# Cross-attention and FFN on one core: first scores by halves, a new order of roundings, and redrawn engine orders

### Which function is being tuned?

```python
# x (4, 256, 256), ctx_2048 (4, 1601, 256), mask (4, 1601), gates (1,)
def _L0_xattn_ref(hidden_states, memory_tokens, memory_mask):
    scores = jnp.einsum('bsd,bmd->bsm', hidden_states, memory_tokens) * scale
    scores = jnp.where(memory_mask[:, None, :], scores, neg_inf)
    attn = jax.nn.softmax(scores, axis=-1)
    readout = jnp.einsum('bsm,bmd->bsd', attn, memory_tokens)
    ...
def _L0_ffn_ref(x, w_gating, w_linear):      # _qdot: both operands rounded to e4m3
    gate_value = jax.nn.gelu(_qdot(x, w_gating[0]))
    ff1 = _qdot(x, w_gating[1])
    return _qdot(gate_value * ff1, w_linear)  # 256 -> 1024 -> 256
x = x + jnp.tanh(g_xattn[0]) * _L0_xattn_ref(_layernorm(x, axis=-1), ctx_2048, mask_BxS2_bk0)
x = x + jnp.tanh(g_ffn[0]) * _L0_ffn_ref(_layernorm(x, axis=-1), L0_ffn_w_gating, L0_ffn_w_linear)
```

### Which lines change?

The first score chunk of query tiles 0 and 1 (A0, A1 in place of S0:0, S1:0) is computed in two halves of 256 context columns, each as soon as its own fill is there (in batch 0, a fill of group 0 holds half of the columns for both halves of D). All four engines' orders are redrawn. In ScalarE's the rounding of the untransposed context (R0:0, R0:1) comes behind the first transposed tiles. In TensorE's, W2, W3 and W4 are two, three and four products of zeros, written to the bank of the weighted sums. The second mask's load is issued behind the first weight load, and in the tail H2 stands ahead of the last weighing (V7), H5 ahead of N2, and all projections behind H15.

```diff
-    WARM = 15
+    WARM = 14
     PE_ORDER = """
-        X0:0 X0:1 C0:1 C0:0 S0:0 C0:2 C0:3 C0:4 S1:0 C0:5 S0:1 C0:6 S1:1 X1 S0:2 S0:3 C1:1 C1:0 S1:2 S1:3
+        X0:0 C0:0 W2 X0:1 C0:1 W3 A0:0 A0:1 A1:0 C0:2 C0:3 A1:1 W4 C0:5 C0:4 S0:1 C0:6 S1:1 C1:0 C1:1 S0:2
+        S0:3 C1:3 C1:2 S1:2 X1 S1:3 C1:5 S2:0 C1:4 P0:1 S2:1 S3:0 P0:0 P0:2 C2:1 S3:1 V0:0 C1:6 P0:3 C2:0
...
-        V6:0 P7:1 V6:1 P7:0 V6:2 V6:3 H1 P7:2 V7:0 V7:1 V7:2 V7:3 H2 H3 N2 H4 H5 H6 N3 H7 H8 H9 H10 H11 H12
-        Y0 H13 H14 Y1 H15 Y2 Y3 Y4 Y5 Y6 Y7"""
+        P7:1 P7:0 H0 P7:2 H1 P6:3 V6:0 V6:1 P7:3 V6:2 V6:3 H2 V7:0 V7:1 V7:2 V7:3 H3 H4 H5 N2 H6 N3 H7 H8 H9
+        H10 H11 H12 H13 H14 H15 Y0 Y1 Y2 Y3 Y4 Y5 Y6 Y7"""
     ACT_ORDER = """
-        X0:0 R0:0 C0:1 C0:0 X0:1 R0:1 C0:2 C0:3 C0:4 R0:3 C0:5 K1 C0:6 X1 R0:2 C1:1 C1:0 E0:0 E0:1 C1:4 C1:3
+        X0:0 C0:0 X0:1 C0:1 R0:0 C0:2 R0:1 C0:3 C0:5 C0:4 R0:3 C0:6 R0:2 C1:0 C1:1 K1 C1:3 R1:2 X1 C1:2 E0:0
     DVE_ORDER = """
-        G0:0 G0:1 X0:0 C0:1 C0:0 X0:1 C0:2 C0:3 C0:4 G1 M0:0 C0:5 C0:6 M1:0 X1 M0:1 C1:1 C1:0 M1:1 C1:4 C1:3
+        G0:0 G0:1 X0:0 C0:0 X0:1 C0:1 C0:2 C0:3 C0:5 C0:4 M0:0 C0:6 G1 C1:0 M1:0 C1:1 C1:3 M0:1 X1 C1:2 M1:1
...
-        H2 H3 L3 H4 H5 H6 H7 H8 H9 H10 H11 Y0 H12 H13 H14 Y1 Y2 H15 Y3 Y4 Y5 Y6 Y7"""
+        H4 L3 H5 H6 W5 H7 H8 H9 H10 H11 H12 H13 H14 Y0 Y1 H15 Y2 Y3 Y4 Y5 Y6 Y7"""
     POOL_ORDER = """
-        Z0:0 B0 Z0:1 Z0:3 F1 F0 Z0:2 B1 I0 Z1:1 Z1:3 I1 Z1:2 Z1:0 Z2:3 B2 F2 F3 Z2:1 B3 Q0 I2 Z2:0 Z2:2 Q1
-        Z3:0 I3 Z3:1 Z3:2 Z3:3 Q2 I4 Q3 I5"""
+        F0 Z0:0 B0 Z0:1 Z0:3 Z0:2 Z1:2 F1 B1 I0 Z1:0 Z1:1 I1 B2 Z2:3 F3 Z1:3 F2 Z2:1 Z2:2 B3 Z2:0 Q0 I2 Q1
+        I3 Z3:1 Z3:0 Z3:2 Z3:3 Q2 I4 Q3 I5"""
...
-            load_mask(1)
             sp_eng.dma_start(graw[:, 0:1], g_xattn.rearrange("(a b) -> a b", a=1).broadcast_to([P, 1])).then_inc(g_in, 16)
             sp_eng.dma_start(graw[:, 1:2], g_ffn.rearrange("(a b) -> a b", a=1).broadcast_to([P, 1])).then_inc(g_in, 16)
             load_w(0)
+            load_mask(1)
             load_w(1)
...
+            def first_scores(j, half):
+                u, c, cols = unit[(j, 0)], ("C", 0, half), slice(BANK // 2 * half, BANK // 2 * (half + 1))
+                if half == 0 and u >= 2:
+                    pe.wait_ge(masked, n_masked[("M", *unit_of[u - 2])])
+                dst = scores[:, 2 * (u % 2), cols]
+                pe.wait_ge(hi_ready, max(n_hi[c], n_hi[x_fill(j)]))
+                for k in range(KD):
+                    nc.tensor.matmul(dst, xT_hi[:, j, k, :], cT_hi[:, k, cols], start=(k == 0), stop=False)
+                pe.wait_ge(lo_ready, max(n_lo[c], n_lo[x_fill(j)]))
+                for k in range(KD):
+                    nc.tensor.matmul(dst, xT_hi[:, j, k, :], cT_lo[:, k, cols], start=False, stop=False)
+                    nc.tensor.matmul(dst, xT_lo[:, j, k, :], cT_hi[:, k, cols], start=False, stop=(k == KD - 1))
+            def idle(n):
+                for _ in range(n):
+                    nc.tensor.matmul(pv[:, 0:BANK // 2], warm[:, 0:P], warm[:, :], start=True, stop=True)
```

More of the change, by code:

```diff
@@ L60, in gated_cross_attention_ffn @@
-        S6:3 V4:1 P5:2 P5:1 S7:0 V4:2 S7:2 V4:3 S7:1 P6:1 P6:0 V5:0 S7:3 N1 P6:3 V5:1 V5:2 V5:3 P6:2 P7:3 H0
-        V6:0 P7:1 V6:1 P7:0 V6:2 V6:3 H1 P7:2 V7:0 V7:1 V7:2 V7:3 H2 H3 N2 H4 H5 H6 N3 H7 H8 H9 H10 H11 H12
-        Y0 H13 H14 Y1 H15 Y2 Y3 Y4 Y5 Y6 Y7"""
-    ACT_ORDER = """
-        X0:0 R0:0 C0:1 C0:0 X0:1 R0:1 C0:2 C0:3 C0:4 R0:3 C0:5 K1 C0:6 X1 R0:2 C1:1 C1:0 E0:0 E0:1 C1:4 C1:3
[L67 to L71, removed]
@@ L74, in gated_cross_attention_ffn @@
-    DVE_ORDER = """
-        G0:0 G0:1 X0:0 C0:1 C0:0 X0:1 C0:2 C0:3 C0:4 G1 M0:0 C0:5 C0:6 M1:0 X1 M0:1 C1:1 C1:0 M1:1 C1:4 C1:3
[L76 to L79, removed]
-        H2 H3 L3 H4 H5 H6 H7 H8 H9 H10 H11 Y0 H12 H13 H14 Y1 Y2 H15 Y3 Y4 Y5 Y6 Y7"""
+        X0:0 C0:0 W2 X0:1 C0:1 W3 A0:0 A0:1 A1:0 C0:2 C0:3 A1:1 W4 C0:5 C0:4 S0:1 C0:6 S1:1 C1:0 C1:1 S0:2
@@ new lines, in gated_cross_attention_ffn @@
+        S0:3 C1:3 C1:2 S1:2 X1 S1:3 C1:5 S2:0 C1:4 P0:1 S2:1 S3:0 P0:0 P0:2 C2:1 S3:1 V0:0 C1:6 P0:3 C2:0
+        V0:1 P1:0 P1:1 V0:2 C2:3 S3:2 V0:3 S2:2 S2:3 P1:2 S3:3 V1:0 P1:3 C2:2 X2 V1:1 V1:2 V1:3 X3 P2:2 S4:0
+        P2:1 C2:4 C2:6 S4:1 S5:0 P2:3 C2:5 P2:0 S5:1 P3:1 V2:0 P3:0 V2:1 C3:2 V2:2 S4:2 P3:2 P3:3 V2:3 S4:3
+        S5:2 C3:1 S5:3 C3:4 C3:0 V3:0 C3:3 V3:1 C3:5 V3:2 V3:3 P4:0 C3:6 S6:0 P4:1 P4:2 S6:1 P4:3 S6:2 S6:3
+        V4:0 V4:1 P5:0 P5:1 P5:2 S7:0 V4:2 N0 V4:3 P6:2 S7:2 S7:3 N1 P5:3 S7:1 V5:0 P6:0 P6:1 V5:1 V5:2 V5:3
@@ new lines, in gated_cross_attention_ffn @@
+        P7:1 P7:0 H0 P7:2 H1 P6:3 V6:0 V6:1 P7:3 V6:2 V6:3 H2 V7:0 V7:1 V7:2 V7:3 H3 H4 H5 N2 H6 N3 H7 H8 H9
+        H10 H11 H12 H13 H14 H15 Y0 Y1 Y2 Y3 Y4 Y5 Y6 Y7"""
+    ACT_ORDER = """
+        X0:0 C0:0 X0:1 C0:1 R0:0 C0:2 R0:1 C0:3 C0:5 C0:4 R0:3 C0:6 R0:2 C1:0 C1:1 K1 C1:3 R1:2 X1 C1:2 E0:0
+        C1:5 C1:4 P0:1 E0:1 K3 P0:0 P0:2 C2:1 E1:0 R1:0 P0:3 C1:6 R1:3 C2:0 E1:1 P1:0 R1:1 K2 C2:3 P1:1 P1:2
+        P1:3 C2:2 X2 E2:1 E2:0 X3 P2:2 E3:0 C2:6 C2:4 P2:1 R2:1 C2:5 P2:3 P2:0 R2:3 P3:1 R2:0 P3:0 E3:1 R2:2
+        C3:2 P3:2 P3:3 C3:1 C3:4 C3:0 E4:0 C3:3 E4:1 E5:1 C3:5 P4:0 E5:0 C3:6 R3:3 P4:1 P4:2 P4:3 R3:2 R3:1
+        R3:0 P5:0 P5:2 P5:1 E6:1 E6:0 P6:2 N0 P5:3 N1 P6:0 P6:1 E7:0 E7:1 P7:1 P7:0 H0 P6:3 H1 P7:2 H2 P7:3
+        H3 H4 H5 N2 H6 N3 H7 H8 H9 H10 H11 H12 H13 H14 H15"""
@@ new lines, in gated_cross_attention_ffn @@
+    DVE_ORDER = """
+        G0:0 G0:1 X0:0 C0:0 X0:1 C0:1 C0:2 C0:3 C0:5 C0:4 M0:0 C0:6 G1 C1:0 M1:0 C1:1 C1:3 M0:1 X1 C1:2 M1:1
+        G3 C1:5 C1:4 P0:1 W0 P0:0 C2:1 P0:2 M2:0 P0:3 C1:6 G2 C2:0 M3:0 P1:0 A0 P1:1 W1 C2:3 P1:2 M2:1 C2:2
+        P1:3 X2 M3:1 U0 X3 P2:2 A1 C2:6 C2:4 P2:1 W2 P2:3 C2:5 P2:0 M4:0 M5:0 P3:0 P3:1 W3 C3:2 A2 P3:3 P3:2
+        M4:1 C3:1 C3:4 M5:1 C3:0 U1 C3:3 A3 C3:5 P4:0 U2 C3:6 U3 P4:1 M6:0 L0 P4:2 P4:3 M6:1 P5:0 P5:2 P5:1
+        L1 A4 P6:2 U4 M7:0 M7:1 P5:3 P6:1 P6:0 A5 P7:1 W4 H0 P7:0 P6:3 U5 A6 H1 P7:2 P7:3 H2 L2 U6 A7 U7 H3
+        H4 L3 H5 H6 W5 H7 H8 H9 H10 H11 H12 H13 H14 Y0 Y1 H15 Y2 Y3 Y4 Y5 Y6 Y7"""
@@ L98, in gated_cross_attention_ffn @@
     n_scored = {(s[1], s[2] // 2): i + 1 for i, s in enumerate(s for s in pe_order if s[0] == "S" and s[2] % 2 == 1)}
-    unit = {(s[1], s[2] // 2): i for i, s in enumerate(s for s in pe_order if s[0] == "S" and s[2] % 2 == 0)}
+    unit = {(s[1], s[2] // 2): i for i, s in enumerate(s for s in pe_order if s[0] in "AS" and s[2] % 2 == 0)}
     unit_of = {u: s for s, u in unit.items()}
@@ L727, in _ @@
             pe.wait_ge(warm_ready, 1)
-            for _ in range(WARM):
-                nc.tensor.matmul(pv[:, 0:BANK // 2], warm[:, 0:P], warm[:, :], start=True, stop=True)
+            idle(WARM)
             pe.wait_ge(ident_ready, 2)
@@ L733, in _ @@
                     fill(s)
+                elif s[0] == "A":
+                    first_scores(s[1], s[2])
                 elif s[0] == "S":
                     score(s[1], s[2])
+                elif s[0] == "W":
+                    idle(s[1])
                 elif s[0] == "V":
```

### Where does the old version spend its time?

The page is one execution under the profiler, slowest core; times in us unless marked ns, Lnnn a source line. Parts: engine busy times, 40 slices in busy tenths (PEclk is TensorE's granted clock), DMA queues, the critical chain, the costliest instruction groups (busy, mean ns, idle before and its releaser), DMA issues.

```text
span 130.7 us, 2554 instructions
## 1 busy us (share of the span) xinstructions
PE 123.8 (95%) x887; PEld 106.9 (82%) x887; DVE 102.5 (78%) x242; ACT 77.2 (59%) x142; POOL 87.8 (67%) x136
## 2 busy tenths in 40 slices
PE   6866999999999999999999999999999999999991
PEld 4545899899999996899999899999989894345780
DVE  3643899687999799995799498999786998966662
ACT  3266478688586799563465896943884306755300
POOL 3077989769939999789999605999949705920000
PEclk9999999999999999999999999999999999999999
DMA  3989998800400316900005000001400000000233
GB/s 103 274 225 367 393 358 347 258 19 3 160 5 0 100 63 212 353 5 0 0 5 160 0 0 0 8 0 7 154 0 5 0 0 0 0 5 10 70 121 120
DMA packets 6915, 12.77 MB, mean 98 GB/s; under 512 B 884, under 2 KB 4728, under 8 KB 6904
## 3 DMA queue, kind: packets, MB, share of 16 engines
q1 hardware_dynamic: 6904, 12.62, 29.0%
HBM read 11.57 MB, written 1.05 MB: 97 GB/s over the span
## 4 chain that ended last, share of the span: by engine, by line
PE 81%; DVE 8%; ACT 3%; DMA 3%; issue 1%; SPq 1%; ACTq 0%; DVEq 0%
PE ring L646 15%; PE pv L678 9%; PE pv L686 9%; PE pv L682 9%; PE scores L660 9%; PE scores L663 8%; PE scores L664 8%; PE scores L707 7%; PE ring L723 5%; DMA cn<-in_ctx_dram 3%; DVE cT_lo L509 2%; ACT cT_hi L422 1%; DVE negm L496 1%; DVE xn L548 1%; ACT gate L449 1%
## 5 line engine op out<-in xcount | busy, mean ns | idle before, releaser
L379 POOL TENSOR_TENSOR chl<-cn,chl 128x256 fp32r<-128x256 f32 (+1 forms) x52 | 37.5, 759 | 7.0 <-ACT chl L429 7.0
L509 DVE TENSOR_TENSOR cT_lo<-ring,cT_hi 128x512 fp32r<-128x512 f32 (+1 forms) x28 | 16.7, 627 | 6.7 <-ACT cT_hi L422 6.7
L663 PE MATMUL scores<-cT_lo,xT_hi 128*128 128x512 f32 (+2 forms) x64 | 21.7, 347 | 0.0
L509 DVE TENSOR_TENSOR pT_lo<-ring,pT_hi 128x512 fp32r<-128x512 f32 (+1 forms) x32 | 18.0, 582 | 4.7 <-ACT pT_hi L422 4.7
L422 ACT ACTIVATE pT_hi<-ring 128x512 fp32r<-128x512 f32 (+1 forms) x32 | 15.5, 511 | 10.5 <-PE ring L646 10.3
L664 PE MATMUL scores<-cT_hi,xT_lo 128*128 128x512 f32 (+2 forms) x64 | 21.7, 345 | 0.0
L422 ACT ACTIVATE cT_hi<-ring 128x512 fp32r<-128x512 f32 (+1 forms) x28 | 14.7, 548 | 9.8 <-PE ring L646 9.8
L660 PE MATMUL scores<-cT_hi,xT_hi 128*128 128x512 f32 (+2 forms) x64 | 18.7, 374 | 1.1 <-ACT cT_hi L422 1.1
L678 PE MATMUL pv<-chl,pT_hi 128*128 128x256 f32 (+1 forms) x104 | 19.2, 297 | 0.0
L387 POOL TENSOR_TENSOR ws<-ws,wc 128x256 f32<-128x256 f32 x24 | 16.2, 707 | 3.8 <-DVE wc L558 3.8
L435 ACT ACTIVATE sp<-sp,nb,sr 128x1024 f32<-128x1024 f32 (+1 forms) x16 | 16.8, 1053 | 1.3 <-DVE nb L525 1.3
(11 more groups left out here) (68 smaller groups left out, 198.4 us busy)
## 6 DMA issues: line engine op xcount, KB each, us to landing
cn<-in_ctx_dram SPq DMA_DIRECT2D x11, 512.0 KB, 7.8
ws<-in_L_ffn_w_gating_dram SPq DMA_DIRECT2D x4, 512.0 KB, 6.8
ws<-in_L_ffn_w_linear_dram SPq DMA_DIRECT2D x2, 512.0 KB, 3.9
out_dram<-xs SPq DMA_DIRECT2D x8, 128.0 KB, 1.7
mrow<-in_mask_BxS_bk_dram SPq DMA_DIRECT2D x4, 200.1 KB, 6.5
xs<-in_x_dram SPq DMA_DIRECT2D x1, 768.0 KB, 9.7
cn<-in_ctx_dram SPq DMA_DIRECT2D x2, 256.0 KB, 3.4
cn<-in_ctx_dram SPq DMA_DIRECT2D x4, 65.0 KB
```

The source lines that it names most:

```text
L379: last = nc.gpsimd.tensor_tensor(chl[b % 2][0:parts, t, D:2 * D], cn[b % 2][0:parts, t, :], chl[b % 2][0:parts, t, 0:D].bitcast(f32), ALU. ...
L509: nc.vector.tensor_tensor(dst, bank_view(f, size), hi.bitcast(f32), ALU.subtract).then_inc(lo_ready, 1)
L663: nc.tensor.matmul(dst, xT_hi[:, j % (2 * QT), k, :], cT_lo[:, k, cols], start=False, stop=False)
```

### How long did it take before?

| | us |
|---|---|
| median of 3 runs | 133.63 (131.78 to 134.17) |
| profiled execution: time, span | 132.56, 130.7 |
| TensorE busy (PE) | 123.8 (95%) |
| VectorE busy (DVE) | 102.5 (78%) |
| GpSimd busy (POOL) | 87.8 (67%) |
| ScalarE busy (ACT) | 77.2 (59%) |

### What was predicted before the run?

TensorE was taken as the bound, busy 123.8 of 130.7 us. 133.6 - 1.5 (start) + 0.6 (tail) = 132.7 us, set to 132.4 us because the profiled run of before took 132.56 us; range 130.6 to 134.2 us.

### Faster or slower?

Change in run time: -1.0%.

In one comparison the changed kernel took 130.35 us (median of 5 runs, 130.29 to 131.68) and the kernel before 132.7 us (5 runs, 131.78 to 134.17). The ratio is 0.9897, 95% interval 0.9856 to 0.9939: 1.0% faster. The ratio counts only executions in the chip's faster state, so it is not the quotient of the two medians, 0.982. On the 133.63 us that the prediction started from, the ratio gives 132.3 us, against 132.4 predicted.

The account below looks back on a forecast made before the run.

Parts of the forecast that it names:

- the sum's 132.7 us: Whole kernel: 133.6 us less 1.5 us at the start plus 0.6 us in the tail.
- The start gains 1.5 us: Kernel start: earlier first scores and tile 1's chunk in TensorE's idle time gain 1.4 to 1.8 us, estimate 1.5 us.
- if VectorE follows: Condition on the start's 1.5 us gain: VectorE, busy throughout from 16 to 20 us, must keep up.
- The tail costs 0.6 us: After the last weighing: one hidden tile fewer fills the wait, so most of its 0.87 us turns idle; 0.6 us charged.
- latency of a fixed 6.1 us: Tail: the chain from the last weighing through xn and x2T to the second half's hidden products is latency, 6.1 us.
- 0.2 us for warmer fills: Kernel start: products of zeros lie in waits, and warmer fills give perhaps 0.2 us.

### Why was the prediction right, and where its steps were wrong?

**The outcome and its main cause.** The change made the kernel 1.0% faster (ratio 0.9897), near the 0.9% that was forecast. The account below goes by TensorE's lead: the work that it has done by a given time, each product valued at its usual spacing, against one profiled execution of the kernel before (132.56 us). TensorE does about 1.4 to 1.8 us more work before the third context group has landed at about 12 us, since the second tile's first scores stand ahead of that wait and the first scores begin early. This lead lasts because the second batch's query step (statistics, centring, transposes) stands behind other work. That the step's place decides is shown by the changed kernel with that step drawn forward again: it took 132.16 us against 132.03 (ratio 1.0052, 1.0017 to 1.0086), so all of the gain was gone, with new waits of 0.78 us at the transposes and 0.48 us at the mask and maximum that then came late. The new start by itself, in the kernel before, gave 0.998 (0.9947 to 1.0014). That the start is needed too is read from the traces, where it makes 1.65 of the 1.82 us of the final lead with whole first chunks; the redrawn rest with the old start was not run.

**The time forecast.** The forecast was the sum's 132.7 us drawn down by 0.3 us, on a starting value of 133.63 us, the median of three executions. Later medians of the kernel before were 132.7, 132.17 and 132.03 us (5, 27 and 29 executions), so the starting value was 0.9 to 1.6 us high, and the measured 130.35 us itself lies below the 130.6 us at which the range began. What came near is the difference, and that is partly luck, as its terms show.

**"The start gains 1.5 us."** Right as the size of the lead: 1.43 us at 13 us in the changed kernel's trace, 1.65 to 1.82 us in others with that start. Wrong as a gain. The forecast took it as given that work drawn into an idle stretch comes off the end, because TensorE hardly stopped afterwards. But that TensorE didn't stop at 17.4 us before was a matter of timing: the centred queries of the second batch had been ready for 0.3 us (17.04 us). With the second tile's chunk moved alone, the wait at 12.1 us fell from 1.03 to 0.24 us, a new one of 1.04 us came up at 17.49 us, and the kernel took 132.46 us against 132.17 (ratio 1.0031). The forecast named the condition "if VectorE follows" and didn't price it.

**What made the gain last.** Not the query step's place alone: the kernel before with both the chunk moved forward and the query step moved back took 132.51 us (ratio 1.0037, 0.9993 to 1.0081). Nor does an early query step always cost the lead: with the start alone the transposes came at 16.23 us with a wait of 0.17 us, and 0.80 us of lead was left at 22 us, since VectorE did the second tile's mask and maximum ahead of the step (at 17.00 us, against 19.96 us with the step drawn forward in the changed kernel). VectorE is busy for 7.8 of the 8 us from 16 to 24 us in the changed kernel's trace, so the order of its steps is likely to matter as a whole. Which moves are needed beside the start and the query step was not taken apart.

**Handing back, unforeseen.** In its profiled execution the changed kernel lost 1.1 of its 1.4 us between 18 and 22 us. Two VectorE instructions on 128x2 elements took 0.83 and 0.78 us while GpSimd worked without a pause; in the changed kernel with whole first chunks, one of the same two took 0.17 us and TensorE's next stall was 0.18 us instead of 0.48; without the products of zeros one took 0.15 us and the stall was 0.14 us. The changed kernel's profiled execution took 131.68 us, the slowest of five, the other four 130.3 to 130.5; that these held-up instructions are the cause of the difference is likely and was not isolated. The Trainium skill, "SBUF — State Buffer", section "Who interferes with whom", says that a VectorE instruction in a two-port mode and a GpSimd instruction exclude each other for a whole instruction; these traces agree in the length, 0.15 to 0.17 us when not held up against about 0.8 us, with GpSimd's instructions near 0.74 us long. No row here shows an instruction's mode.

**"The tail costs 0.6 us."** Wrong in sign: the lead grew from 0.64 to 0.88 us there, and from 1.57 to 1.82 us in the kernel with whole chunks. The forecast held the chain behind the last weighing to be latency of a fixed 6.1 us. It was not fixed. From the first hidden product behind the weighing to the second half's it was 6.3 us before (107.73 to 114.04 us) and is 5.1 us now (107.99 to 113.12 us), with one hidden tile of 0.87 us less in it. The step on it that shrank is the normalisation xn, two instructions that span 1.30 us before and 0.72 us after: before, GpSimd rounded the last weights just then (from 110.09 us on, 2.64 us); in the new lists the last weights come later, at 114.34 us. Also, the copy into x2T starts 0.94 us earlier (112.46 in place of 113.40 us): the gelu of the hidden tile H6 stands in front of it on ScalarE in both kernels, but before it waited 0.69 us for VectorE and started at 112.90 us, and now it starts at 111.88 us without a wait.

**What the forecast didn't have.** The profiled execution of before lost about 0.6 us between 50 and 54 us, where TensorE waited for the lo part of the exponentials, and the changed kernel loses nothing there. But this is no fixed cost of the old lists. Three other kernels have the lists of before in this stretch: against that execution, the one with the chunk moved alone won 0.05 us there, the one with the start alone 0.34 us, and the one with both steps moved 0.59 us, about as much as the changed kernel's 0.64 us. The win grows as the two 128x2 instructions of the last batch's statistics, just ahead near 48 us, take less time beside GpSimd: together 1.48 us before and with the chunk moved, 1.21 us and 0.91 us in the other two. The changed lists do these statistics near 26 us. That the hold-up makes the loss is likely and was not isolated.

So the sum of 0.9 us off came out near the truth partly by luck: the tail had the wrong sign, a handing back was missing, and a stall near 52 us wasn't seen. In the steady case (the trace with whole chunks) it is +1.65 at 13 us, -0.43 by 22 us, -0.19 in small drifts by 50 us, +0.68 by 54 us, -0.14 in drifts by 108 us, +0.25 in the tail: 1.8 us against the profiled execution of before, and 1.5 us between the medians (130.65 against 132.17 us).

**Halves and zeros.** Neither carries the gain. With the first scores in whole chunks the ratio was 0.9891 (0.9857 to 0.9926), without the nine products of zeros ahead of waits 0.9916 (0.9883 to 0.9949). The forecast gave the zeros 0.2 us for warmer fills, less than these intervals can tell; in the two profiled executions the granted clock was 1.00 from 4 to 12 us and eight transposes took 1.04 us before and 1.06 us after, so the fills got no faster there. The load order of the second mask wasn't tried by itself.

### What carries over to other kernels?

Work drawn into a wait is a lead, not a gain: follow it to the next arrival that has a time of its own (here a load, its statistics and its centring, 3 us behind its landing) and see whether the engine would now stand there. A step that comes "just in time" in a trace is as much a limit as a visible wait. Compare two traces by the work done at given times; it shows in one table where the lead is made and where it goes. Take as its zero an execution near the kernel's median, or say how far off it is: here the zero was 0.4 to 0.5 us above the median.

### What did the runs show of the hardware?

Tiny VectorE instructions could take as long as large ones beside a busy GpSimd. The 128x2 TENSOR_SCALAR instructions of the statistics took 0.15 to 0.17 us when nothing held them up. With GpSimd at work they took anything from 0.15 to 0.89 us, often 0.77 to 0.79 us, and twice 1.41 us (near 48.3 us in the kernel before and 48.5 us in the one with the chunk moved alone). The 128x1 instructions of the second layer norm took 0.15 to 0.16 us in every trace, also in the middle of a GpSimd instruction. The hold-up goes the other way too: in the changed kernel two VectorE instructions on 128x256 elements (xn) ran at 105.12 us in 0.40 us each, and the GpSimd instruction that started at 105.10 us took 1.28 us, where its like took 0.67 us.

TensorE's granted clock fell in one profiled execution. TensorE stood still for 1.13 us until 8.05 us; within that wait the clock fell to 0.50 (1.2 GHz) and stayed there until past 11 us, with products of 512 columns 0.43 us apart instead of 0.23 us, and 0.9 us less work was done by 13 us than in the kernel with the same start and the full clock. The same wait (1.12 us) in the kernel before left the clock at 1.00. The Trainium skill, "TensorE: Matmul & The Clock Gate", Part 1, says that half rate is TensorE's default, that activity lifts it, and that the moment at which it is lifted varies from run to run. No run here shows why one trace fell and the other did not.

A mean granted clock below 0.99 came in 18 of 80 executions of kernels with the old start, in 1 of 37 with the new start and the zeros, and in 2 of 16 with the new start without them. In the kernel before it hardly cost time: the medians of such executions were 132.28 and 132.20 us, those of the others 131.93 and 131.85 us. With the chunk moved ahead of the wait at 12.1 us it was 133.08 against 132.28 us. The three with the new start took 134.5 to 135.8 us, about 4 to 5 us over the others of their kernels. Estimated from the mean clock of 0.987, a stretch at half speed loses at most 1.7 us of work in 130 us, so the rest of these 4 to 5 us stays open.
